# Moving a batch's last input-projection tile, its silu, its x projection and its first delta projection, and taking row gathers one at a time

## The diff under test

Other steps for the same tasks.

No instruction is added or taken away but for waits. U's last tile moves from step 20, 19 or 18 of a batch to 17, its silus from 23 or 21 to 20, X from 23 or 22 to 21, and the norms with it (XN to 24). For the first pair of tiles of a batch D moves one step back, to 25, with DX, DE and DP; DW and DM stay. Some gate and expert tiles shift by a step. The gathers of the expert rows, two at a step before, now take one step each; the silu of the first batch's rows moves from 62 to 60, that of the second's from 85 to 84, and the second's first gather waits for one output tile and not for two.

```diff
-U_AT = ((), (2, 4, 9, 20), (0, 3, 6, 19), (3, 15, 17, 18))
-G_AT = ((3, 4), (6, 8, 11, 19), (1, 4, 10, 18), (4, 6, 13, 17))
-X_AT = (0, 23, 22, 22)
-SILU_AT = (6, 23, 21, 21)
-E_AT = (13, 15, 18, 21, 25, 27, 30, 31, 34, 39, 42, 45, 48, 52, 56)
-O_AT = ((60, 65, 74, 75), (84, 87, 90, 101), (107, 113, 119, 121))
-GATHER_AT, SILU_ROWS_AT = (58, 79, 100), (62, 85, 105)
+U_AT = ((), (2, 4, 9, 17), (0, 3, 6, 17), (3, 13, 15, 17))
+G_AT = ((3, 4), (6, 8, 11, 19), (4, 5, 10, 18), (4, 6, 14, 18))
+X_AT = (0, 21, 21, 21)
+SILU_AT = (6, 20, 20, 20)
+E_AT = (13, 15, 18, 20, 24, 27, 30, 31, 34, 39, 42, 45, 48, 52, 56)
+O_AT = ((61, 65, 74, 75), (84, 87, 90, 101), (107, 113, 119, 121))
+GATHER_AT, SILU_ROWS_AT = ((58, 59), (78, 79), (100, 101), (102, 103)), (60, 84, 105)
 BEFORE = dict(D=8, DX=7, DE=6, DP=6, DW=5, DM=3)
+BEFORE_FIRST = dict(D=7, DX=6, DE=5, DP=5, DW=5, DM=3)
...
-            for stage, steps in BEFORE.items():
+            for stage, steps in (BEFORE if p % BP else BEFORE_FIRST).items():
...
+    for b, steps in enumerate(GATHER_AT):
+        for tt, q in enumerate(steps):
+            put(q, "FG", b, tt)
     for b, steps in enumerate(O_AT):
-        put(GATHER_AT[b], "FG", b)
-        if b == 2:
-            put(GATHER_AT[b], "FG", 3)
...
                         if b == 1:
-                            pool.wait_ge(out_done, TB * b)
+                            pool.wait_ge(out_done, tt + 1)
...
-                        for tt in range(TB):
-                            tile = TB * b + tt
-                            pool.indirect_dma_start(rows_of(b, tt), None, ys,
+                        tile = TB * b + tt
+                        pool.indirect_dma_start(rows_of(b, tt), None, ys,
```

More of the change, by code:

```diff
@@ L564, in _ @@
                     if t[0] == "FG":
-                        b = t[1]
+                        _, b, tt = t
                         if b == 0:
@@ L569, in _ @@
                         if b == 1:
-                            pool.wait_ge(out_done, TB * b)
+                            pool.wait_ge(out_done, tt + 1)
                         if b == 2:
                             pool.wait_ge(y_taken, JT * (b + 1))
-                        for tt in range(TB):
-                            tile = TB * b + tt
-                            pool.indirect_dma_start(rows_of(b, tt), None, ys,
-                                                    bass.IndirectOffsetOnAxis(ap=slot[:, tile:tile + 1], axis=0)
-                                                    ).then_inc(l_fg[tile], 16)
+                        tile = TB * b + tt
+                        pool.indirect_dma_start(rows_of(b, tt), None, ys,
+                                                bass.IndirectOffsetOnAxis(ap=slot[:, tile:tile + 1], axis=0)
+                                                ).then_inc(l_fg[tile], 16)
                     if t[0] == "OA":
```

## What the kernel has to compute

```python
xn = layernorm(x)                                  # x: 4 batches x 256 steps x 512
u, gate = split(xn @ W_in.T)                       # 1024 channels each
u = silu(causal_conv(u, conv_w) + conv_b)          # 4 taps, each channel for itself
dt, B, C = split(u @ Wx.T, [32, 48])               # 32 + 16 + 16 columns
dt, B, C = rmsnorm(dt), rmsnorm(B), rmsnorm(C)
delta = softplus(dt @ Wdt.T + dt_bias)
for t in range(256):                               # state: batch x 1024 channels x 16
    state = exp(delta[t] * A) * state + (delta[t] * u[t]) * B[t]
    y[t] = sum_n(state * C[t])
s = ((y + u * D_param) * silu(gate)) @ W_out.T
e = argmax(xn @ gate_w.T + gate_b)                 # one expert of 8 for a token
g = silu(xn @ expert_w[e].T + expert_b[e])
out = x + s * g
```

## Baseline

| what | us |
|---|---|
| median of three runs | 563.17 |
| lowest, highest | 563.0, 565.54 |
| the profiled execution's own time | 561.98 |
| its span in the trace | 560.2 |
| VectorE busy (share of the span) | 487.7 (87%) |
| TensorE matmul busy | 456.3 (81%) |
| GpSimd busy | 440.6 (79%) |
| ScalarE busy | 361.9 (65%) |

### Its profile

How to read it: one execution, slowest core, us unless ns; L and a number is a source line. 1 busy time by engine, 2 the same in 40 slices (tenths; PEclk the granted TensorE clock), 3 DMA queues, 4 the chain that set the end, 5 groups by cost and what they waited for, 6 DMA issues and landing times. The chain is left out here.

```text
span 560.2 us, 7029 instructions
## 1 busy us (share of the span) xinstructions
PE 456.3 (81%) x2192; PEld 334.6 (60%) x2192; DVE 487.7 (87%) x465; ACT 361.9 (65%) x798; POOL 440.6 (79%) x229
## 2 busy tenths in 40 slices
PE   6989998799848899989787689889685666687885
PEld 5767556556535567565557667757565554574752
DVE  4779899899958889999899899996889996899982
ACT  2472748677945656678857949575957765785530
POOL 2035639999856469899959999998679999999991
PEclk9976998999959999999997789899988795878989
DMA  8538302665306972346018400030015222000011
GB/s 286 221 116 343 126 23 90 228 235 215 132 2 197 394 259 108 131 154 224 19 39 315 156 20 0 1 94 2 0 45 169 108 58 75 0 2 19 2 56 38
DMA packets 21333, 65.86 MB, mean 118 GB/s; under 512 B 2768, under 2 KB 3024, under 8 KB 19120
## 3 DMA queue, kind: packets, MB, share of 16 engines
q1 hardware_dynamic: 18192, 56.50, 28.4%
q0 software_dynamic: 2256, 8.13, 4.1%
q10 hardware_dynamic: 848, 0.79, 0.5%
HBM read 53.22 MB, written 12.19 MB: 117 GB/s over the span
## 5 line engine op out<-in xcount | busy, mean ns | idle before, releaser
L512 POOL TENSOR_TENSOR st<-st,cb 128x1024 f32<-128x1024 f32 x128 | 299.8, 2358 | 62.6 <-DVE st L824 50.9
L824 DVE TENSOR_TENSOR_SCAN st<-dA,st 128x1024 f32<-128x1024 f32 x128 | 290.3, 2277 | 14.9 <-ACT dA L614 10.2
L614 ACT ACTIVATE dA<-dl,ch 128x255 f32<-128x255 f32 x512 | 212.7, 465 | 39.4 <-DVE st L824 38.7
L1030 PE MATMUL yp<-cst,st 128*128 128x128 f32 x1024 | 146.3, 300 | 15.2 <-POOL st L512 15.2
L1030 PEld LDWEIGHTS yp<-cst,st 128*128 128x128 f32 x1024 | 132.5, 157 | 27.1 <-POOL st L512 19.4
L813 DVE TENSOR_TENSOR st<-wp,bb 128x1024 f32<-128x1024 f32 x97 | 116.2, 1198 | 3.9 <-issue 3.6
L503 POOL TENSOR_TENSOR st<-wsb,bb 128x1024 f32<-128x1024 f32 x31 | 73.1, 2358 | 4.7 <-PE yp L1030 4.7
L1027 PE MATMUL mp<-shared,yd 128*128 128x256 f32 (+1 forms) x224 | 63.7, 439 | 7.1 <-ACT yd L730 3.5
L1027 PE MATMUL mp<-wg,xnt 128*128 128x512 f32 x128 | 61.7, 627 | 3.8 <-DVE ur L848 2.4
L1027 PE MATMUL mp<-shared,xgt 128*128 128x512 f32 x120 | 56.2, 612 | 4.5 <-DMA ebr<-in_exp_b 3.0
L1027 PEld LDWEIGHTS mp<-shared,yd 128*128 128x128 f32 x224 | 44.4, 204 | 21.1 <-issue 11.7
(11 more groups left out here) (123 smaller groups left out, 414.8 us busy)
## 6 DMA issues: line engine op xcount, KB each, us to landing
shared<-in_exp_w SPq DMA_DIRECT2D x15, 1024.0 KB, 5.2
cb<-bc_by_state SPq DMA_DIRECT2D x16, 512.0 KB, 5.7
bb<-bc_by_state SPq DMA_DIRECT2D x15, 512.0 KB, 4.7
tokens_by_expert<-xr POOLq DMA_DIRECT2D x1, 3840.0 KB, 13.4
xg<-tokens_by_expert SPq DMA_DIRECT2D x15, 256.0 KB, 5.5
ebr<-in_exp_b SPq DMA_DIRECT2D x15, 256.0 KB, 6.5
expert_rows<-yr SPq DMA_DIRECT2D x15, 256.0 KB, 2.1
shared<-in_x SPq DMA_DIRECT2D x8, 256.0 KB, 7.9
```

What stands on the lines that cost most here:

```text
L512: nc.gpsimd.tensor_tensor(st[:, q % R_STATE, :], st[:, q % R_STATE, :], cb[:, c * CW:(c + 1) * CW], ALU.mult).then_inc(cm_done, 1)
L614: last = nc.scalar.activation(dA[q % 2][:, n * STEPS + 1:(n + 1) * STEPS], dl[:, i % R_DELTA, 1:STEPS], ACT.Exp, scale=ch[:, j, at:at + 1])
L824: nc.vector.tensor_tensor_scan(st[:, q % R_STATE, :], dA[q % 2][:, :], st[:, q % R_STATE, :], 0.0, ALU.mult, ALU.add).then_inc(scan_done, 1)
L1030: return nc.tensor.matmul(o, src, ident, is_transpose=True, start=start, stop=stop, skip_group_check=True)
```

## Expected

The prediction took VectorE as limit up to about 305 us, then GpSimd: 563.2 - 9.0 - 1.0 (later batch ends) - 0.5 (silu of rows), about 552.7, plus about 1 us of new waits: 553.7 us, range 548 to 560.

## Timing with the edit

Change in run time: +1.2%.

The changed kernel took 570.92 us (median of four runs, 569.75 to 571.77), the kernel before 563.24 us in the same comparison: a ratio over the runs of 1.0122, 95% interval 1.0088 to 1.0156. It is slower, by 7.7 us going by the medians and by 6.9 us going by that ratio.

The account below looks back on a forecast made before the run.

Parts of the forecast that it names:

- 9.0 us that VectorE lost at the first batch end: First batch end: VectorE's waits of 4.12 and 4.86 us should go, and the whole 9.0 us reach the end.
- some new short waits on ScalarE: On ScalarE, whose silus and table loads now stand earlier: new waits take back about 1 us.
- moves in the later stretches: Inside the later stretches: moves are worth little, since GpSimd's work stays the same.
- 0.5 us of gain: Silu of gathered rows, step 62 to 60: most of VectorE's 2.37 us wait goes, 0.5 us counted.
- its way to the other side: ScalarE's first-rows silu waits for the second gather, holding exps; batch-end waits move to x projection; 3 us lost, 566 us.
- GpSimd as the limit behind 305 us: From about 305 us on: GpSimd limits, 82.92 of 85 us busy, then 111.85 of 115 us.
- no limit until 305 us: At the first batch end GpSimd stood idle too and does not limit, so the whole 9.0 us counts.

## Afterwards

### Why the prediction was wrong

**The gain was there, and a little smaller than forecast.** The prediction took away 9.0 us that VectorE lost at the first batch end, because TensorE stood at a delta projection whose norms came two steps later. With that projection alone one step later the kernel took 555.35 us, 0.987 of the time before, a gain of 7.6 us; the two waits of 4.12 and 4.86 us were gone and 4.0 us of shorter ones (2.39 and 1.65 us) had come. The norms, which the prediction wanted two steps earlier as well, were not moved in that kernel: TensorE waited 2.79 us for them where it had waited 7.25, and both of VectorE's waits went all the same. So the chain that the change brings forward to have the norms early was not needed for this gain.

**The step that failed is the term for what the other moves take back.** The prediction gave "some new short waits on ScalarE" about 1 us, and called moves in the later stretches worth little. Measured, everything in the change but that projection costs 570.92 - 555.35 = 15.6 us, twice the gain (14.1 us by the ratios). That is the main cause of the outcome: the change wins 7.6 us and loses about 15 us. It loses them for the most part in three places, where a moved task holds what stands behind it.

1. *The chain brought forward (last input tile, silus, x projection, two expert tiles).* With it put back the kernel took 566.28 us, 1.003 of the time before instead of 1.012; the first two batch ends were 6.0 and 3.7 us shorter. At the first of them, in the changed kernel, TensorE waits 1.74 us for a convolution and ScalarE 3.25 us for the gate tile. So ScalarE begins its 6.6 us of silus and table loads when it has made the exps of chunk 21 (a chunk is one step of the timetable) and no more, and the scan of chunk 22 waits 3.92 us for it. Before, it had the exps of two more chunks ready there. At the other two batch ends the scans wait 3.51 and 4.67 us; VectorE's waits around the three silus were 1.37, 2.17 and 1.48 us before. Half of the chain put back does not mend it: with the input tile one step later the wait for exps fell to 1.57 us at the second batch end, but one of 3.07 us for TensorE's sums came (573.3 us in all); with the silus and the x projection put back and the input tile left forward the second batch end did recover (42.70 us and not 46.66), but the first became 3.5 us longer (573.3 us in all). Which of the tiles in steps 17 to 20 is the worst was not tried.
2. *The silu of the gathered rows, two steps earlier.* The prediction gave it 0.5 us of gain. ScalarE reached it before the second gather was issued, waited 5.68 us, and the scan of chunk 62 waited 6.14 us, where VectorE waited 2.37 us before. With the silu alone put back, chunks 61 to 65 took 16.24 us and not 19.02, the whole 567.7 us. The prediction did name this as its way to the other side, with some 3 us, which is near the 3.8 us more that VectorE waited; but it took the time to end slower only if the delta projection's gain failed as well, and the gain did not fail.
3. *A gate tile in front of an input tile.* The prediction did not price it. The second of the two tiles stands ahead of an input tile on TensorE at its new step, and its copy ahead of the exps of chunk 40 on ScalarE, whose scan waited 1.89 us. With the third batch's first gate tiles put back the kernel took 567.4 us; chunks 36 to 50 took 52.96 us and not 55.67.

By the starts of the scans, in one profiled execution each, the changed kernel is 14.5 us longer than the one with the projection alone moved: 3.5 us at the first batch end, 4.1 at the second, 0.9 at the third, 2.8 around the gate tiles, 2.8 around the silu of the rows, and 0.5 ahead of all these. Where the moves of a place were put back, its stretch returned to about what it takes with the projection alone or below: 80.38 us (82.79) and 42.95 (42.54) with the chain, 52.96 (52.91) with the gate tiles, 16.24 (16.26) with the silu. In whole times the three give about 5, 3.5 and 3.2 us singly by the medians. The last two are not clear of the noise, and the parts act on each other: with the chain put back chunks 36 to 50 and 79 to 95 were 2.8 and 3.1 us longer. TensorE's mean granted clock was 0.90 in both the kernel before and the changed one, so it does not explain the total. It does shift shares between stretches: at the second batch end it was 0.85 in the changed kernel and 0.92 with the projection alone, so a part of the 4.1 us there may be the clock's. The other small moves of the change, of one output tile and of the last batch's tiles among them, were not tried singly.

**The limiting engine was read from an average.** The prediction took GpSimd as the limit behind 305 us, from its 82.92 us of work in 85, and counted waits of VectorE there for little. That stretch is of two kinds. In chunks 61 to 65 GpSimd was busy for all of 15.32 us. In chunks 65 to 79, behind them, VectorE was busy for all of 47.63 us and GpSimd for 46.54 before; VectorE had no gap there in any of the eight kernels (before, changed, six experiments), which took 47.62 to 47.64 us each. A delay ahead of that stretch can't be made good in it: counted from the first scan, the changed kernel entered it 8.3 us behind the kernel before, and left it 8.3 us behind. In the other direction, GpSimd was said to be no limit until 305 us. But right behind the first batch end, in chunks 36 to 39, it was busy without a gap, and with the projection alone moved these took 14.48 us where they took 12.95 before: 1.5 us of the gain went there.

**Order on an engine.** The Trainium skill, page "PSUM — Partial Sum Buffer", section "Engine vs sequencer instructions", says that the queues of ScalarE, VectorE and GpSimd are strictly first in, first out. The trace agrees: ScalarE's exps for chunk 62, whose inputs were there, stood 5.68 us behind a silu that waited for a gather.

### What to carry to other kernels

In a timetable where each engine goes in order, moving a task is not free, even where an earlier place looks safer: ask for each engine what the moved task will wait for at its new place and whose work stands behind it. Take such a change apart: here one moved projection won 7.6 us, and the moves made beside it lost twice as much. Before a block on one engine is moved, look at how much work the busiest engine still has in hand when the block begins, and at the time by which the data that the block reads will have landed. And read the limit stretch by stretch: an engine with 98% of a long stretch may be waiting for one with 100% of a part of it.

### What the runs showed of the hardware

- A switch of ScalarE's table took 1.28 us and nothing more: the load at 142.81 us follows the copy that ends there, and the silu behind it starts at 144.11. The Trainium skill, page "ScalarE: Activation LUTs", section "What ACT_TABLE_LOAD costs", gives 1.283 us for the load and 1.38 us more for a drain. The load agrees with this trace; the drain's time is not to be seen in it.
- The second gather of 128 rows began at 310.97 us, and the silu that waited for it started at 314.77: 3.8 us from issue to use, of which 1.0 us is GpSimd's issuing. ScalarE stood at that silu from 309.09 us on, 1.9 us ahead of the issue.
- A stretch in which one engine has no gap took the same time to about a hundredth of a microsecond from kernel to kernel: 47.62 to 47.64 us for chunks 65 to 79 in eight kernels, at mean granted TensorE clocks from 0.93 to 1.00. Not every stretch repeats like that: chunks 118 to 127 took 28.6 us in the changed kernel and 30.4 us in the one with the silu of the rows put back, whose edit lies elsewhere, and the first scan began between 41.8 and 44.5 us in the eight kernels, which all start alike. So a difference between two scans settles a question only where it is well over such shifts, or where the waits inside the stretch show it.
